# Kept-key attention: selections laid out with the steps outermost, and the roots of a sequence taken one sequence later

**Profiler page.** The page is one execution under the profiler, slowest core; times in us unless marked ns, Lnnn a source line. Parts: engine busy times, 40 slices in busy tenths (PEclk is TensorE's granted clock), DMA queues, the critical chain, the costliest instruction groups (busy, mean ns, idle before and its releaser), DMA issues. The chain is left out here.

```text
span 1244.1 us, 23877 instructions
## 1 busy us (share of the span) xinstructions
PE 1071.4 (86%) x8787; PEld 554.0 (45%) x8787; DVE 930.2 (75%) x2038; ACT 746.3 (60%) x1218; POOL 568.9 (46%) x689
## 2 busy tenths in 40 slices
PE   7939877777966999999998689998886999999998
PEld 4426444444444444444443244444443444444443
DVE  7587766666576788887787488888884787787775
ACT  3654544444513666666665388888884666666664
POOL 6641234444143676666665101122201766666664
PEclk9857877788667999999999599999998999999999
DMA  7000000000005544566641000000004555666652
GB/s 230 2 0 2 2 2 2 2 1 2 1 1 120 120 103 104 108 136 139 136 102 38 1 2 2 2 2 1 2 2 100 119 108 117 128 144 146 145 118 47
DMA packets 46116, 78.94 MB, mean 63 GB/s; under 512 B 4553, under 2 KB 11409, under 8 KB 45617
## 3 DMA queue, kind: packets, MB, share of 16 engines
q1 hardware_dynamic: 46000, 77.41, 29.1%
HBM read 74.26 MB, written 3.15 MB: 62 GB/s over the span
## 5 line engine op out<-in xcount | busy, mean ns | idle before, releaser
L1914 POOL TENSOR_TENSOR stacks<-hid,hid_hi 128x512 f16<-128x512 f32 x256 | 295.5, 1159 | 209.2 <-ACT hid_hi L1830 209.2
L1840 ACT ACTIVATE PS<-PS,m_bg 128x512 f32<-128x512 f32 x256 | 169.0, 660 | 162.2 <-PE PS L1768 161.8
L1871 DVE TENSOR_TENSOR probs<-PS,w_wide 128x512 f32<-128x512 f32 x256 | 176.0, 687 | 92.8 <-ACT PS L1840 91.7
L1876 DVE SCALAR_TENSOR_TENSOR hid<-PS,m_bu,probs 128x512 f32<-128x512 f32 x256 | 192.3, 751 | 9.0
L1612 DVE TENSOR_REDUCE mz<-PS 128x2 f16<-128x512 f32 x256 | 165.3, 691 | 34.1 <-PE PS L1363 31.4
L1830 ACT CAST hid_hi<-hid 128x512 f16<-128x512 f32 (+1 forms) x272 | 165.8, 610 | 26.5 <-DVE hid L1876 25.9
L321 POOL TENSOR_TENSOR var_eps<-moments,epsilon 128x2 f32<-128x2 f32 (+1 forms) x88 | 17.7, 201 | 357.6 <-DVE moments L1647 191.0
L1543 ACT ACTIVATE probs<-PS 128x1024 f32<-128x1024 f32 x128 | 131.5, 1027 | 26.1 <-PE PS L1355 25.6
L1766 PE MATMUL PS<-x_hi,wg_hi 128*128 128x512 f16 x272 | 104.0, 383 | 15.1 <-PEq L515 7.3
L1782 PE MATMUL PS<-hid_hi,wd_hi 128*128 128x512 f16 x256 | 97.2, 380 | 8.4 <-POOL stacks L1914 8.4
L1767 PE MATMUL PS<-x_lo,wg_hi 128*128 128x512 f16 x272 | 104.1, 383 | 0.0
(11 more groups left out here) (229 smaller groups left out, 2110.6 us busy)
## 6 DMA issues: line engine op xcount, KB each, us to landing
w_wide<-w_scratch SPq DMA_DIRECT2D x128, 512.0 KB, 12.5
out_dram<-X SPq DMA_DIRECT2D x8, 256.0 KB, 17.8
w_wide<-wg_dram SPq DMA_DIRECT2D x1, 1088.0 KB, 8.0
w_wide<-wu_dram SPq DMA_DIRECT2D x1, 1088.0 KB, 10.2
w_wide<-wd_dram SPq DMA_DIRECT2D x1, 1088.0 KB, 11.4
w_scratch<-wT SPq DMA_DIRECT2D x16, 64.0 KB, 1.6
X<-x_dram SPq DMA_DIRECT2D x1, 768.0 KB, 5.1
sel<-sel_dram SPq DMA_DIRECT2D x1, 512.0 KB, 4.1
```

The source lines that it names most:

```text
L1840: nc.scalar.activation(gate_shared if k == 0 else gate, gate, ACT.Silu, bias=m_bg[0:m, e:e + 1], scale=1.0 / WS).then_inc(s_silu, 1)
L1871: nc.vector.tensor_tensor(gw[:, r, :], PS[:, (cp + k) % 2, :], w_wide[:, cp, k - 1, :], ALU.mult).then_inc(s_gw, 1)
L1876: nc.vector.scalar_tensor_tensor(hid[:, r, :], PS[:, 2 + (cp + k) % 2, :], m_bu[:, e:e + 1], gw[:, r, :], ALU.add, ALU.mult).then_inc(s_hi ...
L1914: nc.gpsimd.tensor_tensor(hid_lo[:, r, :], hid[:, r, :], hid_hi[:, r, :], ALU.subtract).then_inc(s_hlo, 1)
```

**Old kernel.**

| | before |
|---|---|
| time, median of 3 runs | 1242.13 us (1238.86 to 1245.7) |
| the profiled execution's own time | 1245.95 us |
| its span in the profile | 1244.1 us, 23877 instructions |
| granted TensorE clock, mean | 0.911 |
| PE busy | 1071.4 us (86%) |
| DVE busy | 930.2 us (75%) |
| ACT (ScalarE) busy | 746.3 us (60%) |
| POOL busy | 568.9 us (46%) |
| the 16 compares into `picks` (L1146), first and last start | 86.1 us, 305.6 us |

**Task.**

```python
def _L0_attn_ref(hidden_states, qkv_w, qkv_b, r_w1, r_b1, r_w2, r_b2):
    ...
    k_keep = max(1, int(tgt_len * SPARSITY))          # 102 of 256
    rs_t = jnp.transpose(routing_scores, (0, 2, 1))
    _, top_idx = jax.lax.top_k(rs_t, k_keep)          # per sequence and head
    keep = keep.at[..., top_idx].set(True)
    sparse = jnp.where(keep[:, :, None, :], attn, NEG_INF)
    w = jax.nn.softmax(sparse.astype(jnp.float32), axis=-1)
    out = jnp.einsum('bhqk,bhkd->bhqd', w, v)
    ...
...
x = x + _L0_attn_ref(_layernorm(x, axis=-1), ...)     # 16 heads of width 8
x = x + 0.5 * _L0_ffn_ref(_layernorm(x, axis=-1), ...)
```

**Modification.**

`picks` gets the steps as its outer dimension and the 32 (tile, head) pairs as its inner one, and two buffers in place of three. In the place of the third lies `steps_wide`, the table of steps repeated 32 times, which POOL writes once, in the front. The compare reads `steps_wide` and `places` (repeated along the steps, its pairs contiguous). A `picks` matrix of one pair is now read by PE with a stride of 32 elements (64 bytes). The compare for a row waits for the value matmuls of the row before, where it waited for those of two rows before. On POOL, the roots of sequence `b-1` come after the addition of sequence `b`, and so ahead of the `apply` that follows.

```diff
-        picks = spare16[:, kv_size:kv_size + 3 * pick_size].rearrange("p (b t h k) -> p b t h k", b=3, t=TPB, h=HEADS)
+        picks = spare16[:, kv_size:kv_size + 2 * pick_size].rearrange("p (b k t h) -> p b k t h", b=2, t=TPB, h=HEADS)
+        steps_wide = spare16[:, kv_size + 2 * pick_size:kv_size + 3 * pick_size].rearrange("p (k g) -> p k g", k=KEEP)
...
+                    pool.wait_ge(s_late, 16 * len(late))
+                    nc.gpsimd.tensor_copy(steps_wide, steps16[:].unsqueeze(2).broadcast_to(
+                        [P, KEEP, TPB * HEADS])).then_inc(s_steps, 1)
                     pool.wait_ge(s_split, 1)
...
-                                                    kv_parts[:, t, h, 0:32], picks[:, row % 3, t, h, :],
+                                                    kv_parts[:, t, h, 0:32], picks[:, row % 2, :, t, h],
...
-                        last = nc.tensor.matmul(PS[0:KEEP, VALUES, h * 2 * HD:(h + 1) * 2 * HD], picks[:, row % 3, t, h, :],
+                        last = nc.tensor.matmul(PS[0:KEEP, VALUES, h * 2 * HD:(h + 1) * 2 * HD], picks[:, row % 2, :, t, h],
...
             def dve_picks(dve, row):
-                wait(dve, s_vc_ps, row - 2)
-                nc.vector.tensor_tensor(picks_of(row), every_step, places_of(row), ALU.is_equal).then_inc(s_picks, 1)
+                wait(dve, s_vc_ps, row - 1)
+                nc.vector.tensor_tensor(picks[:, row % 2, :, :, :].rearrange("p k t h -> p k (t h)"), steps_wide,
+                                        places[:, row, :, :].rearrange("p t h -> p (t h)").unsqueeze(1).broadcast_to(
+                                            [P, KEEP, TPB * HEADS]), ALU.is_equal).then_inc(s_picks, 1)
...
                         nc.gpsimd.tensor_tensor(x2, x2, att[:, b % 2, :, :], ALU.add).then_inc(s_att0, 1)
-                        rstds(pool, b * TPB, TPB, b + st0, b % 2)
+                        if b >= 1:
+                            rstds(pool, (b - 1) * TPB, TPB, b - 1 + st0, (b - 1) % 2)
+                    rstds(pool, (BATCH - 1) * TPB, TPB, BATCH - 1 + st0, (BATCH - 1) % 2)
```

More of the change, by code:

```diff
@@ L215, in program @@
         s_places = sem("s_places")
+        s_steps = sem("s_steps")
         s_picks = sem("s_picks")
@@ L1260, in _ @@
                     dve.wait_ge(s_places, 1)
+                    dve.wait_ge(s_steps, 1)
                     dve_picks(dve, 0)
```

**Forecast.** In the kept-key stage a loop through DVE's moments, POOL's normalisation and PE bounds the step. From 1242 us, less 52 (wait) and 8 (compare), plus 16 (strided reads), it forecast 1198 us, range 1178 to 1222.

**Effect.** Run time went up by 2.5%.

| | before | after |
|---|---|---|
| time, median of 4 runs | 1242.07 us (1238.86 to 1245.7) | 1273.72 us (1273.17 to 1274.45) |
| the profiled execution's own time | 1245.95 us | 1273.38 us |
| span in the profile | 1244.1 us | 1271.5 us |
| first compare to last compare (15 steps) | 86.1 to 305.6 us | 84.4 to 328.0 us |
| that, for one step on average | 14.6 us | 16.2 us |

The ratio is 1.0254, with a 95% interval of 1.0225 to 1.0283: the kernel became slower by 2.5%. The loss lies in the stage that was changed. The two profiled executions differ by 27.4 us (1271.5 less 1244.1); from the first compare to the last the kernel now takes 243.6 us, where it took 219.5 us, 24.1 us more, and the end of the stage, from the last compare to the first matmul of the linear layer behind it, takes 4.4 us more. Nothing outside the stage moved by more than 2 us.

What follows compares the result with a forecast made beforehand.

Steps and rivals of the forecast that it cites:

- the price of the strided reads: PE's 64 matmuls a step: strided loads about half slower, a little for keys; 1 us a step, 16 us in all.
- strongest way to slower: Strided reads cost PE four times the time: 6.6 us more a step, 105 us in all, 1287 us; slower 0.04.
- The wait for the normalised rows: PE's wait for rows normalised by POOL goes whole with roots a sequence later: 11 times 5.03 us, 52 us taken.
- That the gain and the cost add: Kept-key stage: gains and strided-read cost summed, 1242 - 52 - 8 + 16 = 1198 us.
- The faster compare: DVE's compare halves from 3.55 to 1.8 us but waits for the value matmuls' end: 0.5 us a step, 8 us.
- The table in the front: POOL's copy of the table falls into its idle time in the front; no term in the sum.

**Why the prediction was wrong.**

**The cause of the measured outcome.** The kernel became slower, by 2.5%, because TensorE (PE) reads the 0/1 selections of each (tile, head) pair, 102 elements of `picks`, with a stride of 64 bytes. With these reads packed and everything else of the change in place (a kernel that leaves the selection out) it took 1176.6 us, against 1273.7 us with them strided: the reads cost 97 us, some 6 us for each of the 16 sequences, and the rest of the change would have gained 66 us (1242.9 less 1176.6). In one step the 32 value matmuls, whose stationary operand is strided, took 5.61 us for 1.65 us, and the 32 key matmuls, whose moving operand is strided, 1.56 us for 0.54 us. A step was 6.3 us longer than with packed reads (17.14 and 10.86 us): 3.9 us at the value matmuls, 0.4 us at the key matmuls, and 2.0 us in the rest of the step, with the same matmuls, where the granted clock stood at 0.50 for some 4 us and with packed reads at 1.00. With strided reads the clock fell in each of the last 12 steps, with packed ones in three of them. By what means they bring it down no run here shows.

**The step that failed: the price of the strided reads.** The prediction put them at "about half slower, with a little for the keys", 1 us a step and 16 us in all, and put the clock behind them at nothing. They cost 97 us. None of the rows read beforehand shows such a read, and the number was a guess in the sum that decided its sign. Measured, a stationary read of 102 columns takes 45 ns packed, 48 ns at a stride of 4 bytes, 95 at 8 and 175 to 190 from 16 bytes on: four times, not one and a half. The prediction had named this case as its strongest way to slower, four times the time in 64 matmuls, and gave it 1287 us. That came near, in part because two errors offset each other: it had 6.6 us more a step in the matmuls, where 5.0 us were measured, and nothing for the clock. It left this case the small chance of 0.04 without a row that spoke against it. The Trainium skill, on its page SBUF — State Buffer, in the section on the DMA port swizzle, says that each access that crosses into a new line of 16 bytes pays a penalty; at 64 bytes every access does, and the 175 ns bear that out. It also holds that two accesses to a line suffice, and there the measurement decides against it: at 8 bytes a read cost double.

**The wait for the normalised rows: right.** The prediction held that POOL, with the reciprocal roots taken a sequence later, would have the rows ready in time, and counted 52 us. With that part alone the kernel took 1192.4 us for 1242.9 us, 50.5 us less, and in the changed kernel no instruction waits for the rows. Two readings on the way were off. The steps with the wait begin with the sixth compare, not the fourth: the step without it that the prediction cites runs from the fifth compare to the sixth. And 5.03 us is what the longest of them has too much; from the sixth compare to the last the steps take 16.55 us on average, 4.7 us more than 11.84.

**That the gain and the cost add: wrong.** With the layout changed and the roots taken as before, the kernel took 1275.6 us, the same as with both: the roots' part, worth 50 us alone, is worth no more than 2 us behind the slow reads. While PE spends 5.61 us on the value matmuls, the normalisation is done behind them in either order. The slow reads fill the time that PE stood idle before, and the clock is as low with them as it was with the idle time (a mean of 0.80 over a step in both).

**The faster compare: right in kind, too small in size.** It took 1.85 us for 3.55 us, as forecast (half). The prediction counted only 8 us for it, 0.5 us a step, because it let the compare wait, with two buffers, for the end of the value matmuls, 1.1 us later than before. That wait does not exist: in the changed kernel the compare started at 208.42 us, while the value matmuls ran from 208.22 to 213.83 us. With packed reads the whole change was 15.8 us faster than the roots' part alone, so the faster compare is worth twice what was counted, 1.05 us a step. The page VectorE: DVE Perf Modes of the Trainium skill, in its section on the mode 2×_1P, gives two results a cycle where all elements have 16 bits and step by one; before, the operand `places` was repeated in the innermost dimension. That fits the trace, which has 3264 elements in 3.55 us before and in 1.85 us after, though no run here varied that operand alone.

**The table in the front: right.** Its copy on POOL took 2.90 us, and POOL still stood idle for 5.68 us behind it, waiting for weights.

**What to carry to other kernels.**

A layout is paid for by all who read it. To halve one compare of 3.55 us, this change gave 64 matmuls a step a stride of 64 bytes, and lost 97 us where the faster compare and the removed wait together could have brought 66; before turning a buffer round, price its readers with one run that alters only their access pattern. And a gain on one path and a cost on another are not summed without asking whether the cost comes to lie in the very time that the gain would free.

**What the runs showed of the hardware that had not been expected.**

The strided loads go at one speed whatever clock TensorE is granted. The value matmuls of the changed kernel alone (L936) in two stretches of equal length, with the columns us, PE busy, PEld busy, PEclk, DMA share and GB/s:

```profile
208.50:211.00 2.50, 2.50 (x16) 2.50 (x16) 1.00 0.00 0
211.00:213.50 2.50, 2.50 (x16) 2.50 (x16) 0.56 0.00 0
```

Sixteen lie whole or in part in 2.50 us at a mean granted clock of 1.00, and as many at 0.56; 5.61 us for 32 is 0.175 us for one. The packed ones of the kernel before (L931), all 32 of a step, do go by the clock, with 2.89 us at 0.50 and 1.65 us at 1.00:

```profile
103.31:106.20 2.89, 2.89 (x32) 2.81 (x32) 0.50 0.02 6
206.05:207.70 1.65, 1.65 (x32) 1.55 (x32) 1.00 0.00 0
```

The limit of the strided loads is not in TensorE's clock, then.

The granted clock also fell while PE had no idle time. In the changed kernel it went from 1.00 to 0.50 within the value matmuls; the profile calls PE busy for all of it. It did so too in some steps with packed reads (13.62 us at 0.75, right behind one of 10.86 us at 1.00) and with the roots' part alone (13.68 us behind 11.91 us); in the step before, PE stood idle for 0.85 and 1.84 us in all. What sets those steps apart from their neighbours no run here shows. A busy engine in the profile is no promise of a full clock.

The compare and the normalisation share something: before, one of the two normalisations took up to 4.2 us under the compare of 3.55 us, in the changed kernel up to 2.1 us under the compare of 1.85 us, and 0.8 us alone. The excess, 3.4 and 1.3 us, grows with the length of the compare and stays below it. In the stretches shown, the slow one ends some 0.6 us after the compare: before at 210.75 for 210.17, in the changed kernel at about 210.9 for 210.27. With the new layout and the roots taken as before, both normalisations begin before the compare, and none takes more than 0.81 us. That looks as if one that begins under the compare stands still until it ends; no run here tested that by itself.
